# A Sinkhorn and LSTM kernel as one program: low weights formed in place, transposes of h placed inside the work ahead

## The chip, the cores and the metric

The kernel runs on one core of a Trainium2 chip. The metric is the device time of one execution in microseconds. Before the change the median of three runs is 1582.44 us (1578.94 to 1584.61).

## What is computed

```python
# x: (2, 2048, 512); r = fside: (2, 2048); c = cond: (2, 512); Wx, Wh: (512, 2048); b: (2048,)
K = exp(-x / 0.1); K = K / max(K.sum(axis=(-2, -1)), 1e-12)          # per batch
u, u_prev, v = r, 1, 0
for _ in range(31):                                                   # Sinkhorn, stops changing when
    active = max(sqrt(sum((u - u_prev)**2))) > 1e-9                   # u has settled
    v_new = c / max(K^T u, 1e-12); u_new = r / max(K v_new, 1e-12)
    u, u_prev, v = where(active, (u_new, u, v_new), (u, u_prev, v))
x = x + u * K * v                                                     # residual
# LSTM over the 2048 positions of each batch, hidden size 512, h0 = c, c0 = 0
z_t = x_t @ Wx + b + h_{t-1} @ Wh;  i, f, o, g = split(z_t)
cell = sig(f) * cell + sig(i) * tanh(g);  h_t = sig(o) * tanh(cell)
out = x + h
```

## The kernel before

**Layout.** B = 2 batches are cut into CH = 64 chunks each, so that 128 chunks lie on the 128 partitions and each has L = 32 positions (steps). The recurrence over 2048 positions is done as repeated passes over 32 steps, in which every chunk starts from what the neighbouring chunk ended with in the pass before.

**The Sinkhorn part** (lines 224 to 572, a block of its own). K is split into three bf16 parts, kept twice in SBUF: as k_part, and turned. An iteration on TensorE is form_w for batch 0 and 1 (48 matmuls each, L535), then form_kv for batch 0 and 1 (48 each, L547), with small sums between them at fixed positions: add_dif at position 6 and add_w(0) at position 7 of form_w(1), add_w(1) at position 7 of form_kv(0). A position is four matmuls. VectorE transposes and reduces each result (L427, L429), decides whether the iteration still counts (decide, L459 and L461), and forms v (form_v, L434 to L377) and u (form_u). GpSimd (POOL) keeps the u and v that count and forms u_dif, ScalarE squares it and also exponentiates x again, step by step (L320), for the later residual; SyncE (SP) stores that as e_scratch. At the end SP waits for w_done of both batches, then loads x of two steps and the eight weight chunks of 1 MB (wx 0 to 3, wh 4 to 7, L262) to w_raw, which lies where k_part was. A second block (L574) clears the semaphores of the first.

**The passes** (a third block, from L715). SP loads the bias in four pieces (L745). ScalarE and VectorE round the weight chunks from w_raw to weights (round_w, float32r). Then four passes run. z is four PSUM banks of 512 columns (b = 0 to 3); each holds the four gates of 128 hidden units.
- First pass, 32 steps. TensorE: recur_all adds h @ Wh (16 matmuls, L1451), in halves q = 0 and 1 by the half of h they need; first_ahead projects x of the next step (16 matmuls, L1434), and behind all four banks turns h(0) (turn_h, L1428) and x of the step after next (turn_x, L1422). turn_h(1) stands behind the second bank of the recurrence. VectorE: split_x, four bias additions (L1145), cell and h (L1168 to L1180), with form_p for four steps ahead in front of form_h(1). ScalarE: gates, squash(0), take_ht(0), squash(1), take_xt, take_ht(1). POOL adds the residual to x (form_x1, L923). SP stores and loads per step: x, e, x1, xt, h as g_scratch, z.
- The low parts of the weights (weight minus its rounded value) are formed by POOL in the first pass (form_lo, L927), from a second load of the weights to low_raw, one chunk every fourth step (L755), four pieces a chunk. From step 8 on one piece follows each form_x1; the last eight pieces follow the last form_x1 in a row. The place of low_raw is that of w_raw and overlaps it.
- Second pass, 32 steps: adds x @ the low parts (32 matmuls, L1439 and L1440) and the recurrence of the change in h (16). turn_h(0) and turn_h(1) stand behind banks 1 and 2.
- Third pass, 32 steps: adds old h @ the low part of Wh (add_lo, 16 matmuls, L1447), then turn_h(0), and the recurrence through recur_all.
- Last pass, 24 steps again: z is copied to PSUM by a matmul with the identity (L1564), then recur_all.

An exact version stands behind a condition (unsettled) and is not entered here. Each engine runs its list in the order written; waits are semaphores put by hand.

## Time and profile before

| | before |
|---|---|
| median of 3 runs | 1582.44 us |
| the profiled execution: its time, its span | 1579.36 us, 1577.6 us |
| TensorE matmul busy (PE) | 1461.9 us, 93% |
| TensorE weight load (PEld) | 1013.8 us, 64% |
| VectorE (DVE) | 1021.7 us, 65% |
| ScalarE (ACT) | 629.7 us, 40% |
| GpSimd (POOL) | 251.0 us, 16% |
| DMA | 350.4 MB, mean 222 GB/s |
| mean granted TensorE clock | 0.98 |

The profile is one execution recorded in hardware; the span runs from the first to the last instruction, and the execution's own time is 1.8 us longer. Busy time of matmuls is modelled, since they are pipelined: that an engine is busy does not mean that it is at its peak. In the page's row of TensorE by fortieths of the span the engine is low in the first two slices (K is split and turned) and drops to 7 tenths at the hand-over from the Sinkhorn part to the first pass. "L1451" is a line of the kernel. "A <-B" means that engine A sat idle until B released it.

### The profile page before, as it was taken

How to read it: one execution, taken by the hardware profiler on the slowest of the kernel's cores; microseconds unless marked ns; L12 is line 12 of the kernel's file. 1: busy time of each engine (PE TensorE's matmuls, PEld its weight loads, DVE VectorE, ACT ScalarE, POOL GpSimd, SP SyncE). 2: the span in 40 equal slices, each digit the busy share in tenths (PEclk: the TensorE clock that was granted, in tenths of full speed). 3: DMA queues.
4: the chain of work that ended last, by engine and by line, in shares of the span. 5: the costliest groups of instructions: out<-in, count | busy, mean ns of one | idle time of the engine just before them, and what ended most of it. 6: DMA issues, size and time to landing. Idle time of an engine off the chain costs nothing.

```text
span 1577.6 us, 33475 instructions
## 1 busy us (share of the span) xinstructions
PE 1461.9 (93%) x11845; PEld 1013.8 (64%) x11845; DVE 1021.7 (65%) x2482; ACT 629.7 (40%) x1721; POOL 251.0 (16%) x376
## 2 busy tenths in 40 slices
PE   3699999999579999998999999999999999999997
PEld 3544444444356767676888888888777777756664
DVE  7766666666477877777554545555677777754455
ACT  7801101101234544444343434333455555544454
POOL 0011111111112222223111101010111111111111
PEclk8799999999889999999999999999999999999999
DMA  5011111111788887887777777777899998667774
GB/s 227 17 46 53 40 53 53 40 53 53 286 286 298 317 303 293 302 297 264 294 280 268 281 270 278 270 280 258 297 306 309 308 302 278 221 226 247 239 242 151
DMA packets 103089, 350.41 MB, mean 222 GB/s; under 512 B 11534, under 2 KB 13590, under 8 KB 77456
## 3 DMA queue, kind: packets, MB, share of 16 engines
q1 hardware_dynamic: 103056, 350.02, 62.3%
q8 instruction: 15, 0.25, 0.1%
q14 instruction: 18, 0.15, 0.0%
HBM read 191.91 MB, written 157.29 MB: 221 GB/s over the span
## 4 chain that ended last, share of the span: by engine, by line
PE 61%; DVE 5%; DMA 4%; issue 1%; SPq 1%; ACT 0%; DVEq 0%; ACTq 0%
PE z L1451 27%; PE z L1439 7%; PE z L1440 7%; PE z L1447 7%; PE z L1564 5%; PE z L1434 4%; DMA e_step<-e_scratch 4%; PE p_s L1428 2%; PE p_b L1428 2%; DVE gates L1170 1%; DVE gates L1168 1%; DVE ht L1187 1%; SPq L745 1%; DVE z_old L1145 1%; DVE h L1180 0%
## 5 line engine op out<-in xcount | busy, mean ns | idle before, releaser
L1451 PE MATMUL z<-weights,ht 128*128 128x512 f32 x1904 | 494.9, 404 | 22.8 <-DVE ht L1187 17.8
L1451 PEld LDWEIGHTS z<-weights,ht 128*128 128x128 f32 x1904 | 343.7, 189 | 127.8 <-DVE ht L1187 38.7
L1025 ACT ACTIVATE gates<-z_old 128x384 f32<-128x384 f32 x256 | 131.9, 515 | 269.5 <-DVE z_old L1152 210.6
L1439 PE MATMUL z<-lows,xt 128*128 128x512 f32 x512 | 205.7, 402 | 0.1
L1440 PE MATMUL z<-weights,xt 128*128 128x512 f32 x512 | 200.4, 391 | 0.0
L535 PE MATMUL z<-k_part,u_parts 128*3 128x512 bf16 x2976 | 169.5, 379 | 1.9 <-ACT turned L334 1.9
L547 PE MATMUL z<-turned,v_parts 128*3 128x512 bf16 x2976 | 169.2, 379 | 0.1
L1152 DVE TENSOR_TENSOR z_old<-z,z_old 128x512 f32<-128x512 f32 x128 | 79.5, 684 | 118.6 <-PE z L1451 118.6
L1030 ACT ACTIVATE gates<-cell 128x256 f32<-128x256 f32 x240 | 100.1, 417 | 119.0 <-DVE cell L1175 118.9
L955 POOL TENSOR_TENSOR g_new<-g_old,ht 128x512 f32<-128x512 f32 x54 | 70.2, 1301 | 481.8 <-PE z L1451 481.8
L1168 DVE TENSOR_TENSOR gates<-gates,cell 128x256 f32<-128x256 f32 x232 | 110.6, 477 | 54.8 <-ACT gates L1026 54.2
L1434 PE MATMUL z<-weights,xt 128*128 128x512 f32 x496 | 118.9, 392 | 12.3 <-DVE z_old L1145 12.3
L341 ACT ACTIVATE u_dif_sq<-u_dif 128x16 f32<-128x16 f32 x62 | 12.8, 208 | 294.4 <-POOL u_dif L285 294.4
L427 DVE STREAM_TRANSPOSE rows<-z 128x512 f32<-128x512 f32 x124 | 89.0, 717 | 55.5 <-PE z L547 28.4
L547 PEld LDWEIGHTS z<-turned,v_parts 128*3 128x3 bf16 x2976 | 64.0, 85 | 93.9 <-DVE v_parts L377 27.4
L1447 PE MATMUL z<-lows,xt 128*128 128x512 f32 x512 | 121.4, 389 | 0.0
L535 PEld LDWEIGHTS z<-k_part,u_parts 128*3 128x3 bf16 x2976 | 69.5, 86 | 79.6 <-ACT turned L334 2.0
L1434 PEld LDWEIGHTS z<-weights,xt 128*128 128x128 f32 x496 | 94.0, 190 | 32.3 <-issue 12.7
L1180 DVE TENSOR_TENSOR h<-gates 128x256 f32<-128x256 f32 x240 | 101.5, 423 | 13.2 <-ACT gates L1030 13.2
L1145 DVE TENSOR_TENSOR z_old<-z,bias_row 128x512 f32<-128x512 f32 x128 | 82.5, 686 | 41.5 <-PE z L1451 39.1
L1447 PEld LDWEIGHTS z<-lows,xt 128*128 128x128 f32 x512 | 96.1, 188 | 20.0
L1440 PEld LDWEIGHTS z<-weights,xt 128*128 128x128 f32 x512 | 96.3, 188 | 18.5
(148 smaller groups left out, 1867.6 us busy)
## 6 DMA issues: line engine op xcount, KB each, us to landing
z_old<-z_scratch SPq DMA_DIRECT2D x88, 1024.0 KB, 4.9
z_scratch<-z_old SPq DMA_DIRECT2D x64, 1024.0 KB, 4.7
z_scratch<-w_raw SPq DMA_DIRECT2D x24, 1024.0 KB, 10.9
g_old<-g_scratch SPq DMA_DIRECT2D x88, 256.0 KB, 3.1
xt_scratch<-xt SPq DMA_DIRECT2D x32, 512.0 KB, 5.1
g_scratch<-g_new SPq DMA_DIRECT2D x56, 256.0 KB, 2.0
turned<-in_x_dram SPq DMA_DIRECT2D x8, 1024.0 KB, 12.0
e_step<-in_x_dram SPq DMA_DIRECT2D x32, 256.0 KB, 2.8
```

The lines of the kernel that those rows point to most:

```text
L535: last = pe.matmul(z[g * W:g * W + PARTS, b, :], u_high[par][:, :, b, s], k_part[:, b * S + s, i, :], start=(j == 0 and i == 0), stop=(j = ...
L547: last = pe.matmul(z[g * W:g * W + PARTS, 2 + b, :], v_high[:, :, b, k], turned_rows[:, b * S:(b + 1) * S, i, k, g * W:(g + 1) * W], start ...
L1025: nc.scalar.activation(gates[:, b, 0:3, :], opened[:, 0:3, :], ACT.Sigmoid)
L1030: nc.scalar.activation(gates[:, pair(q), 3, :], cell[:, pair(q), :], ACT.Tanh).then_inc(ph.squashed, 1)
L1145: dve.tensor_tensor(z_old[:, j, b, :, :], bank(b), bias_row[:, b, :, :], ALU.add).then_inc(first.pre_ready, 1)
L1168: dve.tensor_tensor(gates[:, pair(q), 1, :], gates[:, pair(q), 1, :], before[:, pair(q), :], ALU.mult).then_inc(ph.mult_ready, 1)
L1180: dve.tensor_tensor(h[:, pair(q), :], gates[:, pair(q), 2, :], gates[:, pair(q), 3, :], ALU.mult).then_inc(ph.h_ready, 1)
L1434: pe.matmul(z[:, b, :], xt_hi[:, j, k, :], columns(wx_hi, k, b), start=(k == 0), stop=False)
L1439: pe.matmul(z[:, b, :], xt_hi[:, j, k, :], columns(wx_lo, k, b), start=(k == 0), stop=False)
L1440: last = pe.matmul(z[:, b, :], xt_lo[:, j, k, :], columns(wx_hi, k, b), start=False, stop=False)
L1447: pe.matmul(z[:, b, :], g_hi[:, j, k, :], columns(wh_lo, k, b), start=(k == 0), stop=False)
L1451: last = pe.matmul(z[:, b, :], ht[:, j, k, :], columns(wh_hi, k, b), start=(starts and k == 0), stop=(k == HB - 1))
```

## The change

- The three blocks become one. The semaphores of the Sinkhorn part are cleared by SP in step 0 of the second pass. To have enough of them at once, the eight of the weight loads are those of the cost loads (chunk_in), and those of passes three and four are taken after the release of the early ones.
- Sinkhorn loop: form_v(0) stands in front of decide; add_dif moves from position 6 to 10; u_dif is formed in front of keep_u, behind u_ready; e is exponentiated two steps further ahead; the last u is kept by VectorE.
- The weights, the first two x and the bias (one DMA instead of four) are issued by ScalarE: wx when form_w(0) of the last iteration is done, the rest when form_w(1) is.
- low_raw and its eight loads go. w_raw and lows are one place; form_lo subtracts the rounded weight there in place. 16 pieces are formed in steps 8 to 23 of the first pass, 16 in steps 2 to 17 of the second, behind sum_g.
- Start of the first pass: step 0 begins when wx is rounded; wh is rounded behind the cells of step 0.
- First pass: TensorE runs projections of banks 0 to 2, turn_x, turn_h(0), projection of bank 3. ScalarE takes x in front of take_ht(0). VectorE forms p behind form_h(1).
- Third pass: turn_h(0) stands in front of the last add_lo.
- recur_all (passes one, three and four): turn_h(1) behind bank 0; bank 2's first matmul of q = 0 in front of the wait for the second half of h, its second behind bank 1; bank 3 last.

```diff
-        weights = place("weights", [P, KC + HB, G4], F32R)
-        sb("weights_home", [P, KC + HB, G4], F32)
+        lows = place("lows", [P, KC + HB, G4], F32R)
+        sb("lows_home", [P, KC + HB, G4], F32)
...
-                    for k in range(KC + HB):
-                        w = wx_v[k] if k < KC else wh_v[k - KC]
-                        sp.dma_start(w_raw[:, k, :], w).then_inc(w_in[k], 16)
...
+                        act.wait_ge(w_done[0], ITERS + 1)
+                        for k in range(KC):
+                            load_w(k)
+                        act.wait_ge(w_done[1], ITERS + 1)
+                        for j in range(2):
+                            nc.scalar.dma_start(x_step[:, j, :], x_v[:, j, :]).then_inc(x_in[j], 16)
+                        nc.scalar.dma_start(bias_row[:], bias.partition_broadcast(P)).then_inc(bias_in, 16)
+                        for k in range(KC, KC + HB):
+                            load_w(k)
+                        nc.scalar.preload_act_table_set("sigmoid_and_others")
+                        act.wait_ge(kv_done[1], ITERS + 1)
...
                         def iteration(it, par):
                             add_parts(w_sums, 0, 0, it, w_done, w_turned, w_summed)
-                            decide(it, par)
                             form_v(it, 0)
+                            decide(it, par)
...
-                        form_w(it, par, 1, {6: lambda: add_dif(it), 7: lambda: add_w(it, 0)})
+                            form_w(it, par, 1, {7: lambda: add_w(it, 0), 10: lambda: add_dif(it)})
...
-                        if s % 4 == 3:
-                            k = s // 4
-                            w = wx_v[k] if k < KC else wh_v[k - KC]
-                            sp.dma_start(low_raw[:, 4 * k:4 * k + 4, :].rearrange("p g m -> p (g m)"), w) \
-                                .then_inc(piece_in[k % 2], 16)
...
+                            if s == 0:
+                                for done in solved_with:
+                                    sp.sem_clear(done)
...
+                        with pool.Fori(2, 2 + KC) as i:
+                            four_x1(i, -11, 8)
+                        with pool.Fori(2 + KC, L // 4) as i:
+                            four_x1(i, -11)
...
+                        def sum_and_low(s, i, j):
+                            sum_g(second, s, i, j, None)
+                            form_lo(s - 2 + 4 * KC)
...
                         squash(first, s, 0)
+                            if xt and not start:
+                                take_xt(s + 2, i + 1, j)
                         if not last:
                             take_ht(s + 1, (s + 1) // 2 if isinstance(s, int) else i + j, 1 - j, 0)
                         squash(first, s, 1)
...
-                        if more:
-                            form_p(s + 4, i + 2, j)
                         form_h(first, s, 1)
+                            if more:
+                                form_p(s + 4, i + 2, j)
...
+                        def recur_all(ph, s, j, turn_first):
+                            def half(q, b, ks=range(2)):
+                                recur(ph, j, q, b, ks=ks)
+                            pe.wait_ge(ph.ht_ready, ht_count(s, 0))
+                            for b in range(2):
+                                half(0, b)
+                                if b == 0:
+                                    turn_first()
+                            half(0, 2, range(1))
+                            pe.wait_ge(ph.ht_ready, ht_count(s, 1))
+                            half(1, 0)
+                            half(1, 1)
+                            half(0, 2, range(1, 2))
+                            half(1, 2)
+                            half(0, 3)
+                            half(1, 3)
...
                             for b in range(HB):
+                                if b == HB - 1:
+                                    if xt and not start:
+                                        turn_x(s + 2, j)
+                                    turn_h(first, 0, first.h_ready, 2 * s + 1)
                                 project_hi(s + 1, 1 - j, b)
-                        turn_h(first, 0, first.h_ready, 2 * s + 1)
-                        if xt:
-                            turn_x(s + 2, j)
...
                             for b in range(HB):
+                                if b == HB - 1:
+                                    turn_h(third, 0, h_from, h_count + 1)
                                 add_lo(j, b, free, count + b + 1)
-                        turn_h(third, 0, h_from, h_count + 1)
```

## Rows read from the trace of the kernel before

**Rows 1.** Busy time by stretch: span, then each engine's busy time, clock, DMA share, GB/s.
```profile
450.50:741.20 290.70, 267.84 (x1198) 201.82 (x1198) 223.79 (x417) 138.51 (x389) 78.16 (x60) 0.99 0.80 297
...
751.00:1105.00 354.00, 354.00 (x1615) 289.66 (x1615) 189.12 (x434) 134.28 (x372) 39.11 (x31) 1.00 0.75 275
...
1105.00:1390.00 285.00, 264.17 (x1180) 208.54 (x1179) 205.73 (x466) 151.69 (x425) 42.77 (x33) 1.00 0.84 286
```

**Rows 2.** Timeline of one Sinkhorn iteration: start, duration, engine, line, operands, count.
```profile
332.71 4.06 PE L535 MATMUL z<-k_part,u_parts 128*3 128x512 bf16 x72
...
336.59 0.21 PE L524 MATMUL p_s<-dif_sq,ones 128*32 128x2 f32 x8
...
336.92 1.25 PE L535 MATMUL z<-k_part,u_parts 128*3 128x512 bf16 x20
...
337.76 0.36 DVE L377 TENSOR_TENSOR v_parts<-v_parts 128x4 f32<-128x4 f32 x2
...
338.17 1.69 PE L547 MATMUL z<-turned,v_parts 128*3 128x512 bf16 x28
```

**Rows 3.** Timeline of the hand-over from the Sinkhorn part to the first pass.
```profile
400.04 0.72 DVE L427 STREAM_TRANSPOSE rows<-z 128x512 f32<-128x512 f32 x1 [0.66 <-PE z L535]
...
404.35 1.86 SPq L262 DMA_DIRECT2D w_raw<-in_L_cond_Wx_dram  x4
...
411.59 0.19 DVE L485 COPY u_row<-p_s 128x32 f32<-128x32 f32 x1 [1.45 <-PE p_s L570]
...
417.00 9.98 SPq L745 DMA_DIRECT2D bias_row<-in_L_cond_b_dram  x4
...
439.39 2.47 DVE L1145 TENSOR_TENSOR z_old<-z,bias_row 128x512 f32<-128x512 f32 x4
```

**Rows 4.** Busy time by stretch, inside the hand-over.
```profile
412.00:416.00 4.00, 0.00 (x0) 0.00 (x0) 0.00 (x0) 0.00 (x0) 0.00 (x0) 0.54 1.00 414
```

**Rows 5.** Timeline of VectorE, first pass: first bias addition of steps 1, 10, 11, 12, 31.
```profile
450.52 2.67 DVE L1145 TENSOR_TENSOR z_old<-z,bias_row 128x512 f32<-128x512 f32 x4 [1.23 <-PE z L1451]
...
536.81 2.66 DVE L1145 TENSOR_TENSOR z_old<-z,bias_row 128x512 f32<-128x512 f32 x4 [1.19 <-PE z L1451]
...
547.16 2.66 DVE L1145 TENSOR_TENSOR z_old<-z,bias_row 128x512 f32<-128x512 f32 x4 [1.20 <-PE z L1451]
...
555.91 2.66 DVE L1145 TENSOR_TENSOR z_old<-z,bias_row 128x512 f32<-128x512 f32 x4 [1.19 <-PE z L1451]
...
741.18 2.60 DVE L1145 TENSOR_TENSOR z_old<-z,bias_row 128x512 f32<-128x512 f32 x4 [1.99 <-PE z L1451]
```

**Rows 6.** Timeline of steps 12 and 28 of the first pass.
```profile
553.42 0.58 ACT L1002 CAST xt<-p_v 128x512 fp32r<-128x512 f32 x1
...
711.10 6.97 POOL L927 TENSOR_TENSOR lows<-low_raw,weights  x5
...
712.62 1.51 DVE L1170 TENSOR_TENSOR gates<-gates 128x256 f32<-128x256 f32 x1
```

**Rows 7.** Waits in the first pass: who for whom, us in total, times, longest.
```profile
DVE e_step L1131 <- DMA e_step<-e_scratch: 13.6, 7, 2.7
```

**Rows 8.** Chain of waits: 16 projection matmuls of the first pass.
```profile
473.39 3.63 PE z L1434 x16
```

**Rows 9.** Timeline of a step of the second pass.
```profile
1095.49 1.29 POOL L955 TENSOR_TENSOR g_new<-g_old,ht 128x512 f32<-128x512 f32 x1 [10.11 <-PE z L1451]
...
1097.92 0.42 DVE L1168 TENSOR_TENSOR gates<-gates,cell 128x256 f32<-128x256 f32 x1
```

**Rows 10.** Timeline of a step of the third pass.
```profile
1208.43 3.47 PE L1451 MATMUL z<-weights,ht 128*128 128x512 f32 x14
...
1208.72 0.42 DVE L1187 TENSOR_TENSOR ht<-p_s,g_old 128x256 fp32r<-128x256 f32 x1 [0.71 <-PE p_s L1428]
```

**Rows 11.** Timeline of a step of the last pass.
```profile
1458.28 3.47 PE L1451 MATMUL z<-weights,ht 128*128 128x512 f32 x14
...
1458.56 0.42 DVE L1187 TENSOR_TENSOR ht<-p_s,g_old 128x256 fp32r<-128x256 f32 x1 [0.70 <-PE p_s L1428]
```

More of the change, by code:

```diff
@@ L1258, in second_step @@
                             if isinstance(s, int) and s == 0:
[L1259 removed]
+                                dve.wait_ge(third.y_ready, L - REDO)
                             else:
[L1261 to L1265 removed]
@@ L1301, in _ @@
-                    dve.wait_ge(second.g_summed, L - 1)
-                    take_first(third, 0)
-                    take_first(third, 1)
-                    third_step(0, 0, 0, True, before=c_start)
-                    third_step(1, 0, 1, True)
-                    steps(dve, 2, REDO, lambda s, i, j: third_step(s, i, j, True))
-                    for state, then in ((h, h_then), (cell, c_then)):
-                        if state is h:
-                            dve.wait_ge(third.h_ready, 2 * REDO)
-                        else:
-                            dve.wait_ge(third.cell_ready, 2 * REDO)
-                        dve.tensor_copy(then, state[:]).then_inc(then_kept, 1)
@@ new lines, in again_step @@
+                                dve.wait_ge(again.y_ready, s)
+                            form_h(again, s, 0)
+                            update_cell(again, s, 1)
+                            if not last:
+                                if isinstance(s, int) and s == 0:
+                                    dve.wait_ge(third.guarded, L)
+                                else:
+                                    dve.wait_ge(again.guarded, s)
+                                take_delta(again, s + 1, (s + 1) // 2 if isinstance(s, int) else i + j, 1 - j, 0)
@@ new lines, in again_step @@
+                            form_h(again, s, 1)
+                            if not last:
+                                take_delta(again, s + 1, (s + 1) // 2 if isinstance(s, int) else i + j, 1 - j, 1)
+                        dve.wait_ge(third.guarded, L - 1)
+                        take_first(again, 0)
+                        take_first(again, 1)
+                        dve.wait_ge(again.shifted, 16 * B)
+                        again_step(0, 0, 0, before=c_start)
+                        again_step(1, 0, 1)
```

2395 lines of the change are left out of this document (1184 added, 1211 removed).

## The prediction

> **What bounds the kernel now.** I read the views in this order: the page (its forty slices show TensorE at 0.9 or more almost everywhere after the start, with one hole where the Sinkhorn part hands over to the first pass), then the busy time by stretch, the chain of waits, and the timeline of one step of each stage. By stretch, TensorE works 267.8 of 290.7 us in the first pass, 354.0 of 354.0 in the second, 264.2 of 285.0 in the third [rows 1]. So the second pass has nothing to give unless its matmuls change (they don't). What can be won lies in the hand-over, in the first pass, in small stalls of the Sinkhorn loop, and in the order of the third pass. The hand-over is the hole: 450.52 (first bias addition of step 1) minus 411.59 (u_row formed) is 38.9 us for less than 10 us of TensorE work [rows 3, 5].
>
> **The change part by part.** Times are those of the profiled execution, whose own time is 1579.36 us with a span of 1577.6. It lies 3.1 us under the median of the runs, 1582.44; no edit touches the 1.8 us around the span.
>
> **1. Sinkhorn loop, 31 iterations.** A matmul of the loop takes (336.59 - 332.71) / 72 = 0.0539 us. The 20 behind the small sums end at 336.92 + 20 x 0.054 = 338.00, but the next group starts at 338.17: TensorE waits 0.17 us, for the last v_parts at 337.76 + 0.36 = 338.12 [rows 2]. After the change the decision (two VectorE instructions and a wait for add_dif) stands behind form_v(0), so v is ready about 0.25 us sooner and the wait goes. The next wait, for the second v, hangs on w_done of the second half and moves along with it; decide fits between (its sums are read 12 matmuls, 0.65 us, later, and end at about the time w_done falls). POOL's u_dif now waits for u_ready, 0.4 us later than before, but no longer stands behind keep_u. Value: 31 x 0.17 = 5.3 us won. Bounds: nothing won and 2 us lost (decide runs 0.07 us into the second transpose, each time) to 5.6 us won.
>
> **2. Hand-over.** Before: the weights' DMAs are issued on SP from 404.35, behind the x loads, although the half of k_part they overwrite is free at 400.04 [rows 3]. The block boundary with its semaphore clears takes 411.59 to 417.00, 5.4 us. Then SP issues the bias in four pieces, and one of these issues stalls it until 426.98; e and x of step 2 queue behind, form_p(2) and (3) stand in VectorE's order in front of the bias addition, and so step 0 waits until 439.39 [rows 3]. After: ScalarE issues four chunks of wx at about 400.3, then x (0.5 MB), the bias in one piece (1.05 MB) and wh. The pass starts without a boundary; the clears lie on SP in step 0 of the second pass, where the next store that it owes is 5 us away. Step 0: x lands at 400.8 + 4.7 MB / 0.414 = 412.5 [rows 4], u_row stays at 411.7 - 5.3, so x now bounds: x1 by 414.5, turned 415.2, 16 projections at the low clock until 422. That isn't the end of it: step 1 needs all of wh. Bytes until then: 8.39 of weights, 0.5 of x, 1.05 of bias, and about 3 MB of e, x, x1 and xt that SP moves in the meantime: 13 MB / 0.414 = 31.4 us, so the last chunk lands at about 432. These times count from the end of form_w(0) and shift with the 5.3 us of part 1. Then one rounding (1.6 us), form_p(3), form_p(4) and split_x(2), which VectorE does before it adds (2.2 us): the first addition of step 1 comes at 436.5 instead of 450.52. Value: 14 us won. Bounds: 18 won (SP's 3 MB don't delay the weights), 6 won (ScalarE's issues stall as SP's bias issue did, 8.4 us, with the rounding of wx behind them).
> A page bears on this. The load runs at 414 GB/s with the DMA share at 1.00 [rows 4]. By the Trainium skill (DMA: Bandwidth & Descriptors, Issuing engines are not separate DMA queues) a second issuing engine saves only the time to issue, since all transfers interleave on the same 16 DMA engines. By that rule the queue on ScalarE brings none of the 14 us; only the earlier start and the absent boundary do, which is how the sum above is made, and the row agrees.
>
> **3. First pass, step 1 to step 31.** Before: 741.18 - 450.52 = 290.7 us [rows 5], 9.69 a step. An undisturbed step takes 555.91 - 547.16 = 8.75, a disturbed one 547.16 - 536.81 = 10.35 [rows 5]. 30 x 8.75 would be 262.5, so 28.2 us are disturbance. It has two sources. (a) One 1 MB reload of a weight every fourth step goes in front of e on SP's queue: VectorE's form_p waits 13.6 us in all [rows 7], and x lands late, so POOL starts late. (b) form_lo then overlaps VectorE's cell work: five of them in a row take POOL from 711.10 to 718.07, and a VectorE instruction that takes 0.42 takes 1.51 [rows 6]; that one burst costs 5.5 us, nearly every other disturbed step 1.5. After: no reloads (8.4 MB less), 16 form_lo in steps 8 to 23, one a step, behind form_x1, and none in a burst. form_p stands behind form_h(1), where a late e costs less. POOL's two instructions (2 x 1.3) start with the bias additions (2.66 [rows 5]) and end with them. I take 26 of the 28.2 as gone, and keep 2 for the early steps.
> The new order within a step: turn_x and turn_h(0) move ahead of the last projection, and take_xt (0.58 [rows 6]) ahead of take_ht(0) and squash(1) on ScalarE. TensorE's own work is 32 x 3.63 / 16 = 7.26 [rows 8] and eight transposes, about 0.9: 8.2 at least. For it: h is turned 0.9 us earlier relative to the projections, and b3's projection covers its copy. Against it: squash(1) now waits for turn_x, take_xt and take_ht(0), in series. Followed round (turn_x to take_xt 0.7, to take_ht 0.5, to squash 0.3, to h(1) 0.9, to its copy 1.0, then q=1 of b0, nine more recurrent matmuls and 12 projections, 5.3) that makes 8.7. Value: 0.05 a step, 1.5 us won; bounds 0.4 a step won (8.35) to 0.2 lost (8.95, the copy of x wholly in front). Part 3: 27.5 us won, bounds 18 to 39.
>
> **4. Second pass.** sum_g takes POOL until 1096.78; a form_lo behind it lasts to about 1098.08, 0.16 us into the first cell instruction at 1097.92 [rows 9]. In 16 steps; value 0.5 us lost, bounds 0 to 3.
> Here a page speaks against the change. POOL and a VectorE instruction on two SBUF tensors delay each other [rows 6], while bias additions, which read PSUM, stay at 2.66 for four beside POOL [rows 5]. The Trainium skill (SBUF — State Buffer, Who interferes with whom) calls the shared port pair an exclusive lock that whoever issues first holds for its whole instruction. By that rule a form_lo that slips behind the additions would cost its full length; the trace agrees.
>
> **5. Third pass.** turn_h(0) ahead of the last add_lo gains nothing by itself: h is ready only when 12 of the 16 are done, and the last four now stand between it and the recurrence, where before it was the copy (both about 0.9). Behind it one matmul of b2 goes behind q=1. The copy is ready at 1208.72 + 0.42 + 0.05 = 1209.19, TensorE comes to q=1 at 1208.43 + 4 x 0.227 = 1209.34 [rows 10]; now it comes at 1209.11, so 0.13 a step. Value 31 x 0.13 = 4 won; bounds 0 and 9 (0.3 a step).
>
> **6. Last pass, 24 steps.** Same reorder, but here TensorE has no stall: it comes to q=1 at 1458.28 + 0.68 = 1458.96 and finds the copy only at 1458.56 + 0.42 + 0.07 = 1459.05 [rows 11]. 24 x 0.09 = 2 us lost; bounds 3 lost, 1 won.
>
> **Sum.** 5.3 + 14 + 27.5 - 0.5 + 4 - 2 = 48.3. From 1579.4 this leaves 1531.1; from the median 1534.1. I say 1532.
>
> **The rivals.**
> - The new order in the first pass fills TensorE (8.35 a step): 30 x 0.35 = 10.5 more, 1521. For: TensorE waits twice a step now. Against: the ScalarE series above.
> - The order costs instead (8.95 to 9.05): x isn't turned in a wait but in front of h, 9 us less won, 1541. For: ScalarE's queue; against: squash(1) already waits behind take_ht(0) today.
> - The weights don't come earlier in effect: ScalarE's issues stall as SP's did at 417 [rows 3], wx is rounded late, 8 us less won, 1540.
> - form_lo collides in the second pass, which is all TensorE [rows 1]: 16 x 1.1 (1.51 against 0.42 [rows 6]) = 17 us less won, 1549. For: [rows 6]; against: it starts right behind sum_g, and only its last 0.16 us is in the way. This is what the lock rule of the page gives.
> - Slower than before: take_xt stands in ScalarE's order in front of take_ht, so lateness of x now goes straight to the recurrence. A load of x issued at turn_x(s+2) must be added and ready 17 us later; it takes about 5. From latencies above 15 us each step loses what is beyond; for 48 us in 28 steps that is 1.7 a step, 1581 to 1590. Against: the queue gets lighter by 8.4 MB.
>
> **How the numbers follow.** Forecast 0.52 (own range 1524 to 1540), full order gain 0.17, order costs 0.12, late weights 0.09, second pass 0.05, slower 0.03, and 0.02 for a change that leaves the time. For 8 in 10 the range takes in the second rival and third, and part of the fourth, plus the bounds of parts 1 and 2: 1514 to 1550. About 0.3% is what a measurement of this kernel can tell from no change. Faster 0.95, same 0.02, slower 0.03.
>
> **What would show it.** Part 1: an iteration of 10.57 instead of 10.75. Part 2: w_raw issued on ScalarE at about 400 (less the shift), step 1's first addition 14 us earlier, DMA at 414 GB/s. Part 3: no form_p waiting for a DMA after step 4, bias additions spaced 8.7, cell instructions at 0.42. Part 4: second pass 11.4 a step, as now. Part 5: 8.45 instead of 8.59. Part 6: 7.67 instead of 7.58. Wrong would be spacings above 8.9 or below 8.5 in the first pass, or an addition of step 1 later than 440.

## The result and the profile after

| | before | changed kernel |
|---|---|---|
| median of the runs | 1582.96 us (4 runs) | 1526.70 us (4 runs) |
| profiled execution: its time, its span | 1579.36, 1577.6 us | 1530.49, 1528.7 us |
| TensorE / VectorE busy | 1461.9 / 1021.7 us | 1453.8 / 991.9 us |
| DMA | 350.4 MB | 342.0 MB |

The ratio is 0.9657, with a 95% interval of 0.9641 to 0.9674: 56 us less between the medians, 48.9 us between the two profiled spans (the profiled execution of before is one of its shorter ones, 3.6 us under its median; that of the changed kernel is its longest, 3.8 us over its median).

Busy time by stretch of the changed kernel (columns as in [rows 1]): the first pass from step 1 on, the second pass, the third, and the last.
```profile
439.20:697.80 258.60, 256.36 (x1189) 196.12 (x1190) 198.29 (x418) 138.91 (x389) 56.29 (x44) 0.99 0.80 298
710.00:1065.10 355.10, 353.87 (x1615) 288.46 (x1614) 190.35 (x435) 134.22 (x371) 59.17 (x47) 1.00 0.75 275
1073.80:1330.80 257.00, 250.41 (x1118) 191.73 (x1117) 192.84 (x436) 144.62 (x402) 40.19 (x31) 1.00 0.88 299
1338.00:1513.00 175.00, 174.72 (x638) 107.56 (x639) 86.17 (x229) 86.44 (x273) 28.59 (x23) 1.00 0.68 235
```
TensorE is now busy 256 of 259 us in the first pass, where it was 268 of 291. The second pass is as full as before, and POOL does 20 us more in it, the 16 subtractions.

The timeline of the changed kernel at the two ends of the first pass (start, duration, engine, line, operands, count, and in brackets the idle time before and who ended it):
```profile
420.84 2.48 DVE L1067 TENSOR_TENSOR z_old<-z,bias_row 128x512 f32<-128x512 f32 x4 [5.29 <-PE z L1490]
...
428.79 2.35 DVE L1058 CAST weights<-w_raw 128x2048 fp32r<-128x2048 f32 x2
...
437.87 0.75 DVE L1053 SCALAR_TENSOR_TENSOR e_step<-e_step,u_row,v_row 128x512 f32<-128x512 f32 x1 [6.07 <-DMA e_step<-e_scratch]
...
439.14 2.47 DVE L1067 TENSOR_TENSOR z_old<-z,bias_row 128x512 f32<-128x512 f32 x4
...
697.79 1.89 DVE L1067 TENSOR_TENSOR z_old<-z,bias_row 128x512 f32<-128x512 f32 x3 [1.78 <-PE z L1461]
```
They answer to [rows 3] and [rows 5]: step 0's first addition at 420.84 (before 439.39), step 1's at 439.14 (450.52), step 31's at 697.79 (741.18).

From such first additions, all read from the timeline of VectorE, this is where the 48.9 us between the two spans came from. Later tables use the same stages.

| stage | before | after | won | predicted |
|---|---|---|---|---|
| Sinkhorn, 31 iterations | 10.75 each | 10.67 each | 2.6 | 5.3 |
| hand-over, to step 1's first addition | | | 8.8 | 14 |
| first pass, step 1 to 31 | 290.66 | 258.65 | 32.0 | 27.5 |
| on to the second pass | 12.17 | 12.41 | -0.2 | 0 |
| second pass, step 0 to 31 | 353.57 | 354.88 | -1.3 | -0.5 |
| on to the third pass | 8.77 | 8.70 | 0.1 | 0 |
| third pass, step 0 to 31 | 266.27 | 257.03 | 9.2 | 4 |
| rest of the span (last pass) | 195.64 | 197.89 | -2.3 | -2 |
| sum | | | 48.9 | 48.3 |

For this pair of executions the sum came out; four of its terms didn't. Between the medians it falls 8 us short (56.3 against 48.3), and this table doesn't place those 8. The experiments ask for the terms one by one. Each is read in the stage that it touches, so that the total time is only the check.

### The profile page after: what moved, and what is told of

Same layout as the page of the kernel before. It is cut to its first block, busy times and chain, and to the rows that moved or that the text cites. A ratio compares the mean times of both kernels' runs of the same rounds, so it can differ in the third digit from the quotient of the medians.

```text
span 1528.7 us, 33504 instructions
## 1 busy us (share of the span) xinstructions
PE 1453.8 (95%) x11845; PEld 998.9 (65%) x11845; DVE 991.9 (65%) x2483; ACT 631.9 (41%) x1721; POOL 250.3 (16%) x374
## 4 chain that ended last, share of the span: by engine, by line
PE 82%; DVE 9%; DMA 4%; ACT 3%; issue 1%; SPq 1%; POOL 0%; ACTq 0%; DVEq 0%; POOLq 0%
PE z L1461 28%; PE z L1386 11%; PE z L1398 10%; PE z L1449 7%; PE z L1450 7%; PE z L1444 7%; PE z L1578 5%; PE p_s L1438 2%; PE p_b L1438 2%; PE z L1457 2%; DVE gates L1090 2%; DVE gates L1092 1%; DVE w_raw L1085 1%; DVE h L1102 1%; ACT turned L741 1%
## 5 line engine op out<-in xcount | busy, mean ns | idle before, releaser
L1461 PE MATMUL z<-weights,ht 128*128 128x512 f32 x1904 | 487.0, 401 | 3.7 <-DVE weights L1058 2.1
L1461 PEld LDWEIGHTS z<-weights,ht 128*128 128x128 f32 x1904 | 339.5, 188 | 107.4 <-DVE ht L1109 27.4
L1449 PE MATMUL z<-lows,xt 128*128 128x512 f32 x512 | 205.7, 402 | 0.0
L1450 PE MATMUL z<-weights,xt 128*128 128x512 f32 x512 | 200.2, 391 | 0.0
L1090 DVE TENSOR_TENSOR gates<-gates,cell 128x256 f32<-128x256 f32 x232 | 98.3, 424 | 54.8 <-ACT gates L805 54.8
L1444 PE MATMUL z<-weights,xt 128*128 128x512 f32 x496 | 127.6, 400 | 4.7 <-DVE z_old L1067 4.7
L1457 PE MATMUL z<-lows,xt 128*128 128x512 f32 x512 | 129.8, 396 | 0.0
L1449 PEld LDWEIGHTS z<-lows,xt 128*128 128x128 f32 x512 | 96.2, 188 | 18.6 <-issue 0.4
L1457 PEld LDWEIGHTS z<-lows,xt 128*128 128x128 f32 x512 | 93.8, 188 | 17.8
```

What stands on the lines that cost most here:

```text
L1090: dve.tensor_tensor(gates[:, pair(q), 1, :], gates[:, pair(q), 1, :], before[:, pair(q), :], ALU.mult).then_inc(ph.mult_ready, 1)
L1444: pe.matmul(z[:, b, :], xt_hi[:, j, k, :], columns(wx_hi, k, b), start=(k == 0), stop=False)
L1449: pe.matmul(z[:, b, :], xt_hi[:, j, k, :], columns(wx_lo, k, b), start=(k == 0), stop=False)
L1450: last = pe.matmul(z[:, b, :], xt_lo[:, j, k, :], columns(wx_hi, k, b), start=False, stop=False)
L1457: pe.matmul(z[:, b, :], g_hi[:, j, k, :], columns(wh_lo, k, b), start=(k == 0), stop=False)
L1461: last = pe.matmul(z[:, b, :], ht[:, j, 2 * q + k, :], columns(wh_hi, 2 * q + k, b), start=(starts and q + k == 0), stop=(q + k == 2))
```

## The experiments

All times of the table are from the profiled executions. z(1) is the start of the first addition of step 1; one step is the mean of a pass.

| | median us | Sinkhorn | z(1) | first pass | second | third | last, one step |
|---|---|---|---|---|---|---|---|
| before | 1582.96 | 10.75 | 450.52 | 290.66 | 353.57 | 266.27 | 7.59 |
| changed | 1526.70 | 10.67 | 439.14 | 258.65 | 354.88 | 257.03 | 7.68 |
| e1 old recurrent order | 1526.82 | 10.67 | 440.38 | 258.19 | 353.75 | 258.69 | 7.58 |
| e2 old work ahead | 1532.76 | 10.67 | 437.54 | 264.10 | 353.20 | 257.16 | 7.69 |
| e3 reloads back | 1539.33 | 10.67 | 437.80 | 269.16 | 353.18 | 257.18 | 7.69 |
| e4 subtractions in a row | 1541.19 | 10.67 | 438.94 | 268.24 | 353.30 | 257.15 | 7.69 |
| e5 form_p(4) later | 1525.99 | 10.67 | 434.96 | 259.08 | 353.32 | 257.15 | 7.69 |
| e6 before, with two edits | 1570.89 | 10.62 | 446.69 | 294.25 | 353.64 | 258.09 | 7.59 |
| e7 subtractions late | 1543.75 | 10.67 | 439.23 | 258.67 | 369.18 | 257.12 | 7.68 |
| e8 weights by SP | 1528.37 | 10.67 | 438.28 | 257.80 | 353.54 | 257.12 | 7.69 |
| e9 three further edits | 1520.78 | 10.58 | 432.89 | 259.67 | 353.69 | 256.85 | 7.59 |
| e10 changed, again | 1528.76 | 10.67 | 438.98 | 257.83 | 353.68 | 257.27 | 7.68 |

**e1. The recurrent matmuls in their old order.**
```diff
-    half(0, 2, range(1))
     pe.wait_ge(ph.ht_ready, ht_count(s, 1))
-    half(1, 0); half(1, 1); half(0, 2, range(1, 2)); half(1, 2); half(0, 3); half(1, 3)
+    recur 1,0; 1,1; 0,3; 1,2; 1,3      # b2's both matmuls of q=0 ahead of the wait
```


> The changed kernel, with the recurrent matmuls of a step in their old order in the first, third and last pass (two of b2 ahead of q=1 instead of one, b3's first pair ahead of b2's second; h's second half turned behind b1 in the first pass). Theory: the step of the third pass is a ring of latencies (first bank's sum, addition, gates, h, turn, copy, first bank's sum again), and one matmul fewer stands in that ring, 0.23 us. So the third pass goes from 8.29 to 8.45-8.52 a step (+5 to +7 us), the last pass from 7.68 to 7.59 (2.2 us less), the first pass from 8.61 to 8.70-8.80 (+3 to +5 us); total 1527 + 7 = 1534. Rival (the prediction's sum): the order is worth only 0.13 a step in the third pass, the rest of its 0.30 is h turned ahead of the last four products: then 8.42, +4 us, and the total is 1530.

Neither. The first pass stayed (258.19 against 258.65), the third took 1.7 us more, 0.05 a step, and the last pass got 2.4 us back (0.10 a step). The order of the matmuls, which the prediction held to be the third pass's gain and which my theory here held to be even more of it, is worth nothing in sum: the median is 1526.82, where the theory gave 1534 and the prediction's sum 1530. Two first additions of e1's third pass:
```profile
1156.52 2.67 DVE L1085 TENSOR_TENSOR w_raw<-z,z_old 128x512 f32<-128x512 f32 x4 [0.97 <-PE z L1461]
1164.86 2.65 DVE L1085 TENSOR_TENSOR w_raw<-z,z_old 128x512 f32<-128x512 f32 x4 [0.97 <-PE z L1461]
```
They are 8.34 us apart; in the changed kernel they are 8.29 apart, before 8.59. So 0.25 of the 0.30 us must lie in the other edit of that pass, h's first half turned ahead of the last four products. e6 tests that.

**e2. The first pass's work ahead in its old order.**
```diff
     for b in range(HB):
-        if b == HB - 1:
-            turn_x(s + 2, j); turn_h(first, 0, ...)
         project_hi(s + 1, 1 - j, b)
+    turn_h(first, 0, ...)
+    turn_x(s + 2, j)
```
ScalarE copies x behind the second squash again.

> The changed kernel, with the first pass's work ahead in its old order: all 16 projections, then h's first half turned, then x turned; on ScalarE x copied behind the second squash. Theory: x turned while TensorE waits for h is worth what the step gained over the undisturbed step of before, up to 0.15 us: 8.61 goes to 8.70-8.80, +3 to +5 us, total 1531. Rival 1: the gain of the regular step belongs to the order of the recurrent matmuls, and the work ahead is worth nothing: 8.61 stays, total 1527. Rival 2: with the new recurrent order the old work ahead is much worse, because the copy of x then stands between two copies of h: 9.0 a step, +12 us.

The first pass took 264.10, and from step 2 on a step took 8.83 us against 8.60; an undisturbed step of before took 8.75 and 8.82 in turn. The theory had the place right and the size too small (0.15 for 0.23). Over the 29 steps from step 2 on that is 6.7 us; step 1 differs from one execution to the next (9.23 in the changed kernel's profile, 8.01 in e10's, 8.00 here), so the whole passes differ by 5.5 and 6.3. With the old order the changed kernel is back at the undisturbed step of before, so nothing else in the regular step of the first pass won anything. The edit moves h's turn, x's turn and ScalarE's copy of x together; which of them makes the 0.23 isn't shown.

**e3. The reloads back on SP's queue.**
```diff
     sp.dma_start(x1_dram[s], x_step[:, j, :])...
+    if s % 4 == 3:
+        sp.dma_start(w_raw[:, KC + s // 4 % HB, :], wh_v[s // 4 % HB])...   # 1 MB, the same bytes again
```


> The changed kernel, with a 1 MB load of a weight chunk put back on SP's queue behind the store of x1 of every fourth step, ahead of e (eight in all, 8.4 MB; nothing but the start of the second pass waits for them). Theory: of the 28.2 us of disturbance in the first pass of before the reloads made the part in which form_p waited for e (13.6 us) and x came late; they cost 1 to 1.5 us each, +8 to +13 us, form_p or POOL's additions wait for a DMA in these steps, total 1536-1540. Rival: with form_p behind the second h a late e costs nothing, and the disturbance of before was form_lo on POOL beside VectorE's cell work: under 2 us, total 1527-1529.

The theory: +10.5 us in the first pass, 1539.33 in the median. Its steps show more than the sum does. The disturbed steps were 11.88, 10.42, 10.54 and 10.42 us long while a subtraction stood behind each x1, and 9.31 and 9.34 after the last subtraction; the others between them 8.57 to 8.71. In the 11.88 step, which begins with an addition at 481.73, the timelines of POOL and of VectorE say why:
```profile
485.09 1.29 POOL L647 TENSOR_TENSOR x_step<-x_step,e_step 128x512 f32<-128x512 f32 x1 [9.25 <-DMA x_step<-in_x_dram]
...
485.19 1.47 DVE L1106 TENSOR_TENSOR cell<-gates 128x256 f32<-128x256 f32 x1
...
486.34 1.44 POOL L651 TENSOR_TENSOR lows<-w_raw,weights  x1
...
486.58 1.48 DVE L1099 TENSOR_TENSOR gates<-gates,cell 128x256 f32<-128x256 f32 x1
487.99 0.41 DVE L1101 TENSOR_TENSOR gates<-gates 128x256 f32<-128x256 f32 x1
```
and the busy times behind them (columns as in [rows 1]):
```profile
488.80:493.00 4.20, 4.20 (x14) 3.34 (x15) 1.96 (x4) 1.06 (x3) 0.00 (x0) 0.59 0.57 218
```
POOL waited for x, which was late behind the megabyte. Its two instructions then ran not beside the bias additions but beside the cell work, and each held up one VectorE instruction (1.47 and 1.48 instead of 0.42). The 10.42 and 10.54 steps have the same two holds. Two are 2 x 1.05 = 2.1 us, one is 1.05; these steps were 1.85 and 0.75 longer, 0.2 to 0.3 less than the holds add up to. The 11.88 step lost 1.4 more than they did, and the second view shows where: TensorE had waited 1.88 us for h, and then ran its next 4.2 us at a mean granted clock of 0.59, so for most of it at the lower of its two levels (1.2 GHz). In the 10.42 step from 519.42 it waited as long (1.80), but its clock stayed at 1.00. So the reloads cost what they do in two stages, much as the prediction has it ("x lands late, so POOL starts late"): the transfer decides when POOL works, and POOL's place decides what it costs. In the steps behind the last subtraction, POOL's addition to x alone makes the one hold.

**e4. The second pass's subtractions in a row at the end of the first.**
```diff
+    for n in range(4 * KC, 4 * (KC + HB)):
+        form_lo(n)                       # behind the last form_x1
 ...
-    form_lo(s - 2 + 4 * KC)              # second pass
```


> The changed kernel, with the 16 subtractions that it spreads over the second pass done in a row at the end of the first pass instead (21 us of POOL), as the kernel before had a row of eight there. Theory: POOL and VectorE delay each other on two operands in SBUF; a cell instruction takes 0.7-1.5 us instead of 0.42 while the row runs, and some 2.4 steps are longer by 2 to 3 us each: +5 to +8 us at the end of the first pass, total 1532-1535, and nothing gained in the second pass. Rival: the row costs nothing there, since it was the late reload that made the burst of before expensive: under 1 us.

Two steps took 17.07 and 10.57 us instead of 8.67 and 8.6: 10.4 us lost, more than the 5 to 8 expected. The profile is of the shortest of e4's four executions, 1538.59, and two took near 1543.5: the median, 14.5 us over the changed kernel's, holds some 3 to 4 us that no trace shows. POOL and VectorE in that stretch, TensorE's work behind the first long step's wait, and its busy times (columns as in [rows 1]):
```profile
671.26 2.69 DVE L1068 TENSOR_TENSOR z_old<-z,bias_row 128x512 f32<-128x512 f32 x4 [0.52 <-PE z L1462]
...
672.49 21.65 POOL L644 TENSOR_TENSOR lows<-w_raw,weights 128x512 fp32r<-128x512 f32 x16
...
673.87 1.46 DVE L1091 TENSOR_TENSOR gates<-gates,cell 128x256 f32<-128x256 f32 x1
675.25 1.50 DVE L1093 TENSOR_TENSOR gates<-gates 128x256 f32<-128x256 f32 x1
676.79 1.37 DVE L1098 TENSOR_TENSOR cell<-gates 128x256 f32<-128x256 f32 x1
678.08 1.48 DVE L1091 TENSOR_TENSOR gates<-gates,cell 128x256 f32<-128x256 f32 x1
679.48 1.48 DVE L1093 TENSOR_TENSOR gates<-gates 128x256 f32<-128x256 f32 x1
...
682.41 0.69 PE L1439 MATMUL p_b<-ident,h 128*128 128x128 f32 x2 [6.04 <-DVE h L1103]
...
685.74 4.67 PE L1462 MATMUL z<-weights,ht 128*128 128x512 f32 x14
```
```profile
682.00:688.40 6.40, 5.99 (x16) 4.73 (x17) 3.38 (x5) 1.17 (x3) 6.40 (x6) 0.51 0.27 109
```
While POOL's row runs, VectorE gets one cell instruction through for each of POOL's: they start 1.4 us apart, as POOL's do (21.65 / 16 = 1.35). The four additions, which read PSUM, take 2.69 together against 2.47 to 2.66 without a row. Six cell instructions stand stretched ahead of h's first half, which comes 6 us late; two more stretched ones in the second step account for its 2.0 us. The other 2.4 us lie behind h's first half: TensorE had waited 6.04 us, its mean granted clock then was 0.51 (nearly all of it at the lower of its two levels, 1.2 GHz), and its 14 recurrent matmuls took 4.67 us instead of 3.50 one step later. From h's turn to the next first addition it needed 5.92 us, one step later 3.42. h's second half was late too, by stretched instructions; what that would have cost at full clock isn't shown. The row of before has this tail too: from 720 to 724 the mean granted clock was 0.63, so a part of the burst's 5.5 us is the clock.

**e5. form_p(4) behind step 1's cell work.**
```diff
     form_p(3, 1, 1)
-    form_p(4, 2, 0)
     first_step(1, 0, 1)                  # form_p(4) now behind its second h
```


> The changed kernel, with form_p(4) taken out of its place ahead of step 1's bias additions and put behind step 1's cell work. Theory: step 1's first addition came at 439.14 and not at 431 because form_p(4) stands in VectorE's order ahead of split_x(2) and of the additions and waits 6.07 us for e(4), whose load is behind the 4 MB of wh; without it the addition comes at 432-434, 5 to 6 us sooner, and steps 1 to 3 are no longer than 9.2 us each: total 1522. Rival: e(4) and x(4) are needed two steps later all the same, so the wait only moves to POOL and to x's turn of step 2, and nothing or at most 1 us is won: 1526.

In its profile step 1's first addition came at 434.96, 4.2 us sooner than in the changed kernel's, and 4.0 sooner than in e10's. The wait was on the path, as the theory said, but not all of its 6.07 us was won, since the next thing was late:
```profile
430.20 2.35 DVE L1058 CAST weights<-w_raw 128x2048 fp32r<-128x2048 f32 x2
432.47 0.74 DVE L1053 SCALAR_TENSOR_TENSOR e_step<-e_step,u_row,v_row 128x512 f32<-128x512 f32 x1
432.81 0.71 PE L1462 MATMUL z<-weights,ht 128*128 128x512 f32 x2 [1.15 <-DVE weights L1058]
```
the last weights, which here were rounded from 430.20 on, and from 428.79 in the changed kernel's profile. The start of the pass moves by such amounts from one execution to the next: z(1) lies between 437.5 and 440.4 in the eight profiles that have form_p(4) in the change's place (the changed kernel's two, e1 to e4, e7 and e8). Step 31's first addition came at 694.04 against 697.79 and 696.81 (e10). A part of the wait did come back: POOL's addition to a later x came at 447.85, beside step 2's cell work, and step 2 took 9.23 us instead of 8.65. So at step 31 the edit is worth 2 to 4 us, by single profiles. The median, 1525.99, is the rival's number and not the theory's 1522; against the changed kernel's 1526.70 and 1528.76 and e8's 1528.37 it can't tell such a gain surely.

What form_p(4) waits for isn't what the theory had. In the changed kernel the last wh was issued at 403.0 and landed 22.8 us later, at 425.8. The load of e(4) is issued only afterwards, since SP stores step 0's z and x1(2) first:
```profile
428.95 1.01 SPq L440 DMA_DIRECT2D z_scratch<-z_old  x1
...
430.75 1.16 SPq L445 DMA_DIRECT2D e_step<-e_scratch  x1
```
It landed 7.1 us later. The weights are in it only by way of x(2): its load took 6.7 us among them, and POOL and then SP followed.

**e6. The kernel before, with the two small edits alone.**
```diff
-    decide(it, par)
     form_v(it, 0)
+    decide(it, par)
 ...
     for b in range(HB):
+        if b == HB - 1: turn_h(third, 0, h_from, h_count + 1)
         add_lo(j, b, free, count + b + 1)
-    turn_h(third, 0, h_from, h_count + 1)
```


> The kernel before, with two of the change's edits alone, in stages that don't touch. (1) The decision behind form_v(0) on VectorE, TensorE's order as before. Theory: that edit is worth nothing (v was ready 0.89 us after the small sums before and 0.87 after the change; what was won is that the sums stand ahead of the difference on TensorE): an iteration of 10.75 us, within 0.03. Rival (the prediction): it lets v come 0.25 us sooner, 10.58. (2) In the third pass h's first half turned ahead of the last four products, the recurrent order as before. Theory, from the run in which the old recurrent order cost only 0.05 a step: the turn alone takes a step from 8.59 to 8.34, 31 x 0.25 = 7.7 us. Rival (the prediction): nothing by itself, 8.59. Total by the theories 1575, by the rivals 1577.

(1) My theory fell: the iteration went from 10.75 to 10.62, as two of its starts on TensorE show.
```profile
329.63 4.06 PE L535 MATMUL z<-k_part,u_parts 128*3 128x512 bf16 x72
...
340.25 4.06 PE L535 MATMUL z<-k_part,u_parts 128*3 128x512 bf16 x72
```
The decision out of v's way is worth 0.13, near the prediction's 0.17. But then the changed kernel, at 10.67, gives back a third of it somewhere: that is e9's question. (2) The third pass went to 258.09, 8.33 a step. h's turn alone is 8.2 of the 9.2 us won there, where the prediction said "gains nothing by itself". A step of its third pass:
```profile
1170.06 0.42 DVE L1175 TENSOR_TENSOR cell<-gates 128x256 f32<-128x256 f32 x1
1170.19 0.44 PE L1428 MATMUL p_b<-ident,h 128*128 128x128 f32 x2 [0.34 <-DVE h L1180]
1170.39 1.17 PE L1447 MATMUL z<-lows,xt 128*128 128x512 f32 x4
1170.67 0.42 DVE L1187 TENSOR_TENSOR ht<-p_b,g_old 128x256 fp32r<-128x256 f32 x1 [0.19 <-PE p_b L1428]
...
1171.40 0.62 PE L1451 MATMUL z<-weights,ht 128*128 128x512 f32 x2
```
TensorE waits 0.34 for h, but the copy (1170.67 to 1171.09) now runs beside the four products, and is ready before TensorE comes to the recurrence at 1171.40. With the turn behind them TensorE waited 0.52 for the copy in the same place, here in the kernel before:
```profile
1207.73 0.73 PE L1451 MATMUL z<-weights,ht 128*128 128x512 f32 x2 [0.52 <-DVE ht L1187]
```
The first pass, in which e6 is the kernel before, took 294.25 us, 3.6 more than in the profile of before: between steps 3 and 28 it has twelve long steps (9.7 to 11.4 us) where before's profile has eleven (10.0 to 11.2). So the disturbance differs from one execution to the next, and the 290.66 of the table of stages is one value of it.

**e7. The second pass's subtractions held back into the cell work.**
```diff
     sum_g(second, s, i, j, None)
+    pool.wait_ge(second.gates_ready, 4 * s + 2)
     form_lo(s - 2 + 4 * KC)
```


> The changed kernel, with each of the second pass's 16 subtractions held back until the first two gates of its step are open, so that it runs beside VectorE's cell work instead of ending with the additions. Theory: two or three cell instructions beside it take up to 1.4 us instead of 0.42; h comes 1 to 1.5 us later, of which TensorE's slack ahead of h's second turn hides about 0.9: a step of 11.9 to 12.4 instead of 11.40 in 16 steps, +8 to +16 us. Rival: the second pass is all TensorE with slack enough, the stretched instructions are seen on VectorE but a step stays at 11.40 (under 1 us).

The 16 steps took 12.36 to 12.40 us instead of 11.40, 15.5 us in all. One step, POOL and then VectorE:
```profile
859.15 1.29 POOL L644 TENSOR_TENSOR lows<-w_raw,weights  x1 [0.92 <-ACT gates L806]
...
859.28 1.44 DVE L1091 TENSOR_TENSOR gates<-gates,cell 128x256 f32<-128x256 f32 x1
860.65 0.41 DVE L1093 TENSOR_TENSOR gates<-gates 128x256 f32<-128x256 f32 x1
```
and the same place in the changed kernel, where the subtraction starts right behind sum_g:
```profile
838.33 1.30 POOL L644 TENSOR_TENSOR lows<-w_raw,weights  x1
...
839.43 0.48 DVE L1090 TENSOR_TENSOR gates<-gates,cell 128x256 f32<-128x256 f32 x1
```
One subtraction holds one instruction for its whole length (1.44 for 0.42), and the step is 0.98 longer. So the total lies in the expected range by two errors that met: one instruction was stretched and not two or three, and the slack that I had expected of TensorE wasn't there. Where the subtraction's tail only touches the instruction (0.48), nothing is lost. This is the fourth rival of the prediction, priced at 16 x 1.1 = 17 us. It didn't come about because in the changed kernel the subtraction ends 0.2 us after the cell instruction starts, instead of covering it. The Trainium skill (SBUF — State Buffer, Who interferes with whom) calls the port pair that VectorE and GpSimd share an exclusive lock, and says that a VectorE instruction with two inputs in SBUF contends with a GpSimd instruction that reads SBUF, while one with at most one SBUF input doesn't, outside the modes that use both port pairs. The traces of e3, e4 and e7 agree: 1.4 to 1.5 us beside POOL for the first kind, and 2.69 instead of 2.47 to 2.66 for four additions from PSUM.

**e8. The weights issued by SP.**
```diff
-    # ScalarE: load_w(0..3), x, bias, load_w(4..7)
+    # SP, at the same waits: load_w(0..3), x, bias, load_w(4..7)
```


> The changed kernel, with the loads of the weights, x(0), x(1) and the bias issued by SP at the same points instead of by ScalarE. Theory (the prediction's): the load is bound by bytes (414 GB/s), the second issuer brings nothing: step 1's first addition within 1 us of 439, total 1527 within 2. Rival: SP's stores of x1, xt and e's loads now stand behind 10 issues, the last 2 us each, so e(2) and x(2) come later and step 1 moves by 3 to 8 us: 1530-1535.

z(1) at 438.28, the first pass 257.80, the median 1528.37 beside 1526.70 and 1528.76 for the changed kernel: the theory. The second issuer brings nothing that can be measured. The Trainium skill (DMA: Bandwidth & Descriptors, Issuing engines are not separate DMA queues) gives that rule: a second engine that issues transfers saves only the time of issuing them. The run agrees.

**e9. Three further edits, and e10, the changed kernel beside it.**
```diff
-    if b == 0 ...: dve.wait_ge(kept_ready, 2 * it - 1)    # in form_v, behind the reciprocal
+    dve.wait_ge(kept_ready, 2 * it - 1)                   # ahead of the sums of the first half
 ...
-    form_p(4, 2, 0)                                       # as in e5
 ...
+    if ph is again: ...                                   # the old recurrent order, as in e1
```


> The changed kernel with three edits, one stage each. (1) Sinkhorn: VectorE's wait for GpSimd's copy of v (kept_ready) moved from between the reciprocal and the product of form_v(0) to ahead of the sums. Theory: this added wait is why the first v comes 1.23 us behind the small sums on TensorE and not 1.12, as in the run with the old order; without it TensorE's wait for v goes, an iteration of 10.57-10.60 instead of 10.67, 31 x 0.08 = 2.5 us. Rival: the wait is free (kept_ready came long before), and the 0.04 us lie in the order on TensorE: 10.67 stays. (2) form_p(4) behind step 1's cell work: step 1's first addition near 433, 3.7 us sooner than with the change, as its own run showed. (3) The old order of the recurrent matmuls in the last pass alone: 7.59 instead of 7.68 a step, 2.2 us. By the theory 1526.7 - 2.5 - 3.7 - 2.2 = 1518; by the rival 1521.

> The changed kernel itself, unaltered, on the same chip and in the same rounds as the version with three further edits, as the measure for it: 1526 to 1529.

1520.78 us (0.9601 of before, 0.9587 to 0.9615) against 1528.76 (0.9652, 0.9637 to 0.9667) in the same rounds: 8.0 us less, where the theory asked for 8.4, and the fastest version here. Taken by itself the time is the rival's (1521, the theory's was 1518), but e10 is 2.1 us slower than the 1526.7 that both were counted from, and the stages decide: an iteration of 10.58, as the theory had it, which is 2.8 us; 7.59 a step in the last pass; and z(1) at 432.89, 6.1 us before e10's, of it 2.8 by the Sinkhorn part and the rest by form_p(4). Of these 6.1 us only 4.2 are left at step 31, so form_p(4) keeps about 1.5. Two lines of VectorE and one of TensorE from an iteration of e9:
```profile
332.31 0.18 DVE L991 RECIPROCAL w_inv<-p_a 128x4 f32<-128x4 f32 x1 [0.55 <-PE p_a L1368]
...
332.53 0.22 DVE L993 SCALAR_TENSOR_TENSOR v_parts<-w_inv,most,c_s 128x4 f32<-128x4 f32 x1
...
333.20 1.19 PEld L1399 LDWEIGHTS z<-turned,v_parts 128*3 128x3 bf16 x28 [0.32 <-DVE v_parts L934]
```
and the same of the changed kernel:
```profile
334.92 0.18 DVE L991 RECIPROCAL w_inv<-p_a 128x4 f32<-128x4 f32 x1 [0.62 <-PE p_a L1367]
...
335.24 0.22 DVE L995 SCALAR_TENSOR_TENSOR v_parts<-w_inv,most,c_s 128x4 f32<-128x4 f32 x1
...
335.91 1.18 PEld L1398 LDWEIGHTS z<-turned,v_parts 128*3 128x3 bf16 x28 [0.42 <-DVE v_parts L934]
```
From reciprocal to product it is 0.22 us, and 0.32 with a second wait between them, though what that wait asks for, GpSimd's copy of v from the iteration before, had been there for over 6 us. So the change's order of the sums and the difference on TensorE is good (with the wait moved it beats e6's 10.62), and the missing 0.09 was the place of the wait.

## Why the prediction was right and where it wasn't

1532 was forecast, 1526.7 measured, inside the range; the likeliest case happened. The sum of 48.3 fits the 48.9 between the two profiled spans, but that is luck twice over: errors of both signs met in its terms, and the pair is a short execution of before and a long one of the changed kernel. Between the medians 56.3 us were won, and 55.5 in the rounds of e9 and e10, so the sum is 7 to 8 us too small. Where those lie is shown in part: e10's first two passes are 2.0 us shorter than in the changed kernel's profile, and e6's first pass is 3.6 longer than in before's.

1. **Sinkhorn, 5.3 predicted, 2.6 measured.** The step that failed is "v is ready about 0.25 us sooner and the wait goes". The decision's removal was worth 0.13 (e6), and the wait for kept_ready that the change puts between reciprocal and product was priced at nothing: it costs 0.09 an iteration, 2.8 us (e9). TensorE's wait of 0.17 us was halved (to 0.09), not ended.
2. **Hand-over, 14 predicted, 8.8 measured.** Start without a boundary and issues that don't stall came as predicted. The landing of wh didn't: it was at 425.8, where the prediction's 432 less the shift of 2.6 is 429.4. That changed nothing, since the last two chunks stand on VectorE behind step 0's cells and were rounded from 428.79 to 431.14; that this is the forecast's moment (429.4 + 1.6 = 431.0) is luck. The queue on ScalarE gave nothing (e8). The term that failed is "form_p(3), form_p(4) and split_x(2), 2.2 us": from 431.06 to the addition at 439.14 they took 8.1, since form_p(4) was counted with its duration and not with its wait of 6.07 us for an e whose load SP issued only at 430.75. Moved, it gives 4 us at z(1) and 2 to 4 at step 31 (e5). The prediction's own terms, 432 + 1.6 + 2.2, add up to 435.8 and not to 436.5.
3. **First pass, 27.5 predicted, 32.0 measured.** The mechanism was right; two terms were mis-sized. The disturbance, "28.2 us", was counted from a step of 8.75, but undisturbed steps of before take 8.75 (547.16 to 555.91 [rows 5]) and 8.82 (555.91 to 564.73) in turn, which leaves 27; measured against e2, whose order is the old one, it is 290.66 - 264.10 = 26.6, and all of it went. The order, 0.05 a step and 1.5 us in the forecast, gave 0.23 a step and 5.5 us (264.10 - 258.65, e2). The series on ScalarE that was followed round for it made 8.7; the step takes 8.60. Why the series is longer than the step isn't shown. e3 and e4 show the disturbance from both sides: reload, late x, POOL in the cell work, or POOL there by itself; and behind two of the long waits TensorE's granted clock was lower, which the prediction had nowhere.
4. **Second pass, -0.5 predicted, -1.3 measured.** The 1.3 are one step of 12.79 at its start in the profiled execution, where round_xt(3) waited 2.16 us for its load; e10, the same program, has 353.68 there. The subtraction cost nothing, the bound of 0, and e7 shows how near the 16 us were.
5. **Third pass, 4 predicted, 9.2 measured.** Wrong in both halves. The turn of h, "gains nothing by itself", is 8.2 (e6); the recurrent order, held to be all of it, is 1 to 1.7 (e1 and the remainder from e6). The argument set the four products against the copy ("both about 0.9") and overlooked that they are then done at once, so that only one of them is paid.
6. **Last pass, -2 predicted, -2.3 measured.** 7.68 for 7.59, as worked out from 0.09 a step; e1 and e9 give it back.

Of the rivals, the full order gain came about in part (8.60, not 8.35); late weights and the costly order didn't occur. The slower one, x late into the recurrence, has its test in e3: there x was late in earnest, and the steps lost 0.75 to 1.85 us each (3.3 once): holds by POOL account for these, and the low clock for the rest of the 3.3. A delay by take_xt itself shows in none of these steps, nor is it excluded.

What stays open: why the start of the first pass moves by 3 us between executions of like programs (z(1) 437.5 to 440.4). In all eight profiles form_p(4) waits for e(4), whose load lands between 436.3 and 439.1; why that moves no run tested. Step 1 adds a spread of its own, 8.0 to 9.3 us: in the changed kernel's profile TensorE was busy 0.61 of the 5 us up to 440 and then had a mean granted clock of 0.66 up to 445, in e10's it was busy 4.71 and had 1.00.

## What to carry to other kernels

Price a moved instruction with what it waits for, not with its duration: form_p(4) was 0.75 us of work and 6 of waiting. Look up when the load that it needs is issued, not only how many bytes are ahead of it. A wait already satisfied still cost 0.10 us in a chain of dependent small instructions (e9); put such guards where the engine idles anyway. A transfer that is off the path can set when a second engine works, and that engine's place can cost more than the transfer: count how many instructions with two SBUF operands POOL meets, at about 1 us each here, and add what TensorE loses at a lower clock once it has stood idle for them. Before costing a reorder on TensorE, ask what runs beside the moved matmuls; a copy that they hide is the gain.

## What the runs showed of the hardware

- A POOL subtraction of 128x512 (1.30 us) beside VectorE's cell work stretches one VectorE instruction with two SBUF operands from 0.42 to 1.4-1.5 us (e3, e7), and in a row of 16 lets one through for each of its own (e4: starts 1.4 us apart).
- A second, satisfied semaphore wait between two dependent VectorE instructions moved the second from 0.22 to 0.32 us behind the first (e9 against the changed kernel). The Trainium skill (Perfetto Trace Analysis, Identifying Dependency Chains) says that instructions which wait on several engines may have an extra semaphore instruction put ahead of them; no row here shows such an instruction, only the 0.10 us.
- Behind a wait of TensorE its granted clock can fall to the lower of its two levels: 0.51 over 6.4 us behind a wait of 6.04 (e4), 0.59 over 4.2 us behind one of 1.88 (e3); but 1.00 behind one of 1.80 in the same run. So a hold of POOL on VectorE can be paid a second time on TensorE. That the wait makes the clock fall is a reading of these rows; no run varied it.
- At the hand-over the load ran at 420 GB/s beside TensorE, VectorE and POOL at work, against 414 in [rows 4] with every engine idle:
```profile
412.00:416.00 4.00, 2.23 (x7) 1.65 (x8) 2.82 (x2) 0.59 (x1) 3.25 (x2) 0.50 1.01 420
```
